# Small attention's heads and the chunk factors on 32-row tiles of the array, in place of full-height matmuls with masked keys

### Which function is being tuned?

```python
# attention A, per batch and head; kc, vc: 8 chunks of 64 keys
w = softmax(einsum('bhqd,bhckd->bhcqk', q, kc) * 64 ** -0.5)
chunk_out = einsum('bhcqk,bhckd->bhcqd', w, vc)
sum_w = w.sum(-1, keepdims=True)
out = (chunk_out * sum_w).sum(2) / (sum_w.sum(2) + 1e-09)
# attention B, per batch and head of 8
attn = softmax(einsum('bhnd,bhmd->bhnm', q, k) / sqrt(8))
y = einsum('bhnm,bhmd->bhnd', attn, v)
```

### What does the change do?

PB, SB and BC take 32 rows of each operand in place of 128. The two matmuls of a ring tile used to be the same head at two tiles of keys or queries that share the rows; in SB and BC they are now two heads in two different groups of 32 rows, and in PB they are one tile of queries for two heads. The tile's place in eB, eA and maxB is changed to match. GpSimd's masked copies KBj and the semaphore for them are gone, PB waits for KB itself, and the constant that the masked copies added moves into the key's constant column and a bias of the copy into HB. Order, number and shape (128 x 512) of the results of the matmuls stay as they were.

```diff
-    for j in range(HG):
-        c[:, k + 4 + j] = r // 32 == j
-        c[:, k + 8 + j] = r == 32 * j
+    c[:, k + 2] += r % 32 == 0
+    c[:, k + 4] = r % 32 == 0
...
-        KBj = sb("KBj", [P, HG, SEQ], F32R)
...
-            def keys_b(count):
-
-                pool.wait_ge(s_pset, N_PSET)
-                pool.wait_ge(s_KB, count)
-                for j in range(HG):
-                    g.tensor_scalar(KBj[:, j, :], KB[:].bitcast(F32), col(4 + j), col(8 + j), ALU.mult,
-                                    ALU.add).then_inc(s_KBj, 1)
...
-                        s.activation(eB[:, j, :, :], t, ACT.Exp, scale=SCALE_B).then_inc(s_eB, 1)
+                        s.activation(eB[:, 2 * (j % 2):2 * (j % 2) + 2, j // 2, :], t, ACT.Exp, scale=SCALE_B).then_inc(s_eB, 1)
...
-                        s.copy(HB[:], t).then_inc(s_HB, 1)
+                        s.activation(HB[:], t, ACT.Identity, bias=col(4)).then_inc(s_HB, 1)
...
                         if (j, h) == (0, 0):
                             pe.wait_ge(s_QB, it + 1)
-                        if h == 0:
-                            pe.wait_ge(s_KBj, it * 4 + (j + 1))
+                            pe.wait_ge(s_KB, it + 1)
                         for q in range(2):
-                            k = 2 * h + q
-                            mm = t.matmul(tile[:, q, :], QB[:, k * P:(k + 1) * P], KBj[:, j, :], start=True, stop=True)
+                            rows = slice(32 * (2 * h + q), 32 * (2 * h + q) + 32)
+                            mm = t.matmul(tile[:, q, :], QB[rows, j * P:(j + 1) * P], KB[rows, :], start=True, stop=True)
...
+                        kt = 2 * h + j % 2
                         for q in range(2):
-                            mm = t.matmul(tile[:, q, :], spread[:, KT * j + 2 * h + q, :], cfl[:], start=True, stop=True)
+                            head = 2 * (j // 2) + q
+                            rows = slice(32 * head, 32 * head + 32)
+                            mm = t.matmul(tile[:, q, :], spread[rows, KT * head + kt, :], cfl[rows, :], start=True, stop=True)
...
+                        kt = 2 * h + j // 2
                         for q in range(2):
-                            kt = 2 * h + q
-                            mm = t.matmul(tile[:, q, :], KBj[:, j, kt * P:(kt + 1) * P], QB[:], start=True, stop=True)
+                            head = 2 * (j % 2) + q
+                            rows = slice(32 * head, 32 * head + 32)
+                            mm = t.matmul(tile[:, q, :], KB[rows, kt * P:(kt + 1) * P], QB[rows, :], start=True, stop=True)
...
-                        v.tensor_reduce(maxB[:, 2 * h:2 * h + 2, 32 * j:32 * j + 1], t, AX_X, ALU.max).then_inc(s_maxB, 1)
+                        top = maxB[:, j, :].rearrange("p (h m) -> p h m", m=32)
+                        v.tensor_reduce(top[:, 2 * h:2 * h + 2, 0:1], t, AX_X, ALU.max).then_inc(s_maxB, 1)
...
-                        e = eA[:, j, 2 * h:2 * h + 2, :]
+                        e = eA[:, 2 * (j // 2):2 * (j // 2) + 2, 2 * h + j % 2, :]
```

More of the change, by code:

```diff
@@ L268, in build @@
         s_QB = sem("QB_ready")
-        s_KBj = sem("KBj_ready")
         s_maxA = sem("maxA_taken")
@@ L495, in body @@
                     copy_wA((it + 2) % GROUPS)
-                    keys_b(it + 2)
             pool.wait_ge(s_zt0, 1)
@@ L506, in _ @@
             copy_wA(1)
-            keys_b(1)
             pool.wait_ge(s_vc, 4)
```

### What did one profiled run look like?

The page is one execution under the profiler, slowest core; times in us unless marked ns, Lnnn a source line. Parts: engine busy times, 40 slices in busy tenths (PEclk is TensorE's granted clock), DMA queues, the critical chain, the costliest instruction groups (busy, mean ns, idle before and its releaser), DMA issues.

```text
span 1146.7 us, 14971 instructions
## 1 busy us (share of the span) xinstructions
PE 983.8 (86%) x4934; PEld 549.9 (48%) x4935; DVE 741.9 (65%) x973; ACT 563.0 (49%) x726; POOL 187.4 (16%) x304
## 2 busy tenths in 40 slices
PE   2799999999999999999999999999998317834883
PEld 2554545545454545545454545545453315623562
DVE  5767677776867677776867677776864502322675
ACT  3464737364555747374555647474644111212542
POOL 6010201101010202101010102111010061132234
PEclk9799999999999999999999999999999658976998
DMA  7000000000000000000000000000000430010000
GB/s 191 1 1 1 0 0 0 0 0 0 0 0 0 0 0 0 0 0 0 0 0 0 0 0 0 0 0 0 0 1 1 149 89 18 18 39 17 9 9 18
DMA packets 18611, 16.11 MB, mean 14 GB/s; under 512 B 2435, under 2 KB 15238, under 8 KB 18598
## 3 DMA queue, kind: packets, MB, share of 16 engines
q1 hardware_dynamic: 15030, 11.28, 3.4%
q0 software_dynamic: 1552, 3.74, 1.1%
q10 hardware_dynamic: 2016, 0.93, 0.3%
HBM read 10.70 MB, written 5.24 MB: 14 GB/s over the span
## 4 chain that ended last, share of the span: by engine, by line
PE 73%; DVE 9%; issue 6%; ACT 6%; POOL 3%; DMA 2%; SPq 1%; ACTq 0%; DVEq 0%; POOLq 0%; PEldq 0%
PE ps L881 10%; PE ps L822 6%; PE ps L890 6%; PE ps L832 5%; PE ps L823 5%; PE ps L863 5%; PE ps L921 5%; PE ps L897 4%; PE ps L841 3%; PE ps L903 3%; PE ps L911 2%; PE ps L937 2%; PE ps L982 2%; ACT eB L630 2%; PE ps L996 2%
## 5 line engine op out<-in xcount | busy, mean ns | idle before, releaser
L1164 DVE TENSOR_REDUCE maxA<-ps 128x16 bf16<-128x1024 f32 x128 | 156.5, 1222 | 62.6 <-PE ps L921 62.1
L1161 DVE TENSOR_REDUCE maxB<-ps 128x2 bf16<-128x1024 f32 x128 | 156.0, 1230 | 55.4 <-PE ps L832 55.0
L1169 DVE TENSOR_TENSOR eA<-eA,ps 128x1024 f32<-128x1024 f32 x128 | 152.7, 1217 | 22.4 <-PE ps L890 20.8
L627 ACT ACTIVATE eA<-ps 128x1024 f32<-128x1024 f32 x128 | 129.8, 1026 | 64.0 <-PE ps L823 63.9
L630 ACT ACTIVATE eB<-ps 128x1024 f32<-128x1024 f32 x128 | 122.9, 1027 | 12.3 <-PE ps L897 12.3
L881 PE MATMUL ps<-eA,VA 128*64 128x512 f32 x512 | 123.8, 605 | 0.0
L475 POOL TENSOR_SCALAR KBj<-KB,cst 128x512 fp32r<-128x512 f32 x64 | 48.5, 773 | 453.3 <-DVE KB L1200 453.3
L822 PE MATMUL ps<-QA,KAh 128*128 128x512 f32 x256 | 107.8, 421 | 1.6 <-DVE QB L1202 1.6
L823 PE MATMUL ps<-QS,KS 96*128 96x512 f32 x256 | 101.7, 397 | 0.0
L890 PE MATMUL ps<-cfl,spread 128*128 128x512 f32 x256 | 92.4, 452 | 4.9 <-DVE maxA L1164 4.4
L897 PE MATMUL ps<-QB,KBj 128*128 128x512 f32 x256 | 84.9, 425 | 13.3 <-DVE KS L1187 9.2
(11 more groups left out here) (212 smaller groups left out, 1448.4 us busy)
## 6 DMA issues: line engine op xcount, KB each, us to landing
eA<-in_L_ffn_w_dram SPq DMA_DIRECT2D x2, 1024.0 KB, 7.7
by_expert<-cw POOLq DMA_DIRECT2D x1, 1536.0 KB, 8.8
v_all<-by_expert SPq DMA_DIRECT2D x3, 512.0 KB, 5.4
expert_out<-eB SPq DMA_DIRECT2D x6, 256.0 KB, 2.3
acc<-_attn_hidden_states_dram SPq DMA_DIRECT2D x4, 256.0 KB, 6.1
out_dram<-acc SPq DMA_DIRECT2D x4, 256.0 KB, 2.3
cst<-in_constants_dram ACTq DMA_DIRECT2D x1, 512.0 KB, 4.4
eB<-in_L_attn_w_q_dram SPq DMA_DIRECT2D x1, 512.0 KB
```

The source lines that it names most:

```text
L627: s.activation(eA[:, j, 2 * h:2 * h + 2, :], t, ACT.Exp, scale=SCALE_A).then_inc(s_eA, 1)
L1161: v.tensor_reduce(maxB[:, 2 * h:2 * h + 2, 32 * j:32 * j + 1], t, AX_X, ALU.max).then_inc(s_maxB, 1)
L1164: v.tensor_reduce(maxA[:, 2 * h:2 * h + 2, j, 64:64 + NCH], t.rearrange("p q (c k) -> p q c k", c=NCH), AX_X, ALU.max).then_inc(s_maxA, 1)
L1169: v.tensor_tensor(e, e, t, ALU.mult).then_inc(s_wts, 1)
```

### How long did it take before?

| what | value |
|---|---|
| time, median of 3 runs | 1148.71 us (1148.52 to 1151.1) |
| span of the profiled execution | 1146.7 us |
| TensorE matmul busy | 983.8 us, 86% |
| VectorE busy | 741.9 us, 65% |
| ScalarE busy | 563.0 us, 49% |
| GpSimd busy | 187.4 us, 16% |
| TensorE's share of the chain that ended last | 73% |
| mean granted TensorE clock | 0.949 |

### Did it help?

Run time went up by 4.1%.

The changed kernel takes 1194.3 us (1190.98 to 1204.07) where the kernel before takes 1148.62 us: 1.0412 times as long, 95% interval 1.038 to 1.0444. That is slower, and above the range of the prediction. The profiled execution, which spans 1202.3 us, is the longest of the four that were timed; the medians differ by 45.7 us.

What follows compares the result with a forecast made beforehand. The prediction took TensorE to bound the loop: 88 us saved by 32-row pairs streaming together, less 78 us for changes of the array's shape, left a gain of about 10 us, hence 1139 us, range 1085 to 1168 us.

Steps and rivals of the forecast that it cites:

- TensorE was costed at full clock: Whole loop: TensorE busy 743 of 760 us at full granted clock; new matmuls priced from that trace.
- 0.23 us per matmul: Full-height pairs on TensorE: 0.46 us from one start to the next, so 0.23 us per matmul.
- a saving on TensorE moves the end almost one to one: Loop: TensorE bounds it, so what the change saves or adds there moves the end almost equally.
- concurrency: 24 pairs a turn: two 32-row matmuls in different row groups stream together, saving about 0.23 us a pair, 88 us in sixteen turns.
- the cost of a shape: Where 32-row pairs meet other work: 27 new array-shape changes a turn at 0.18 us, 4.9 us a turn, 78 us in all.
- The gain of 10 us that was forecast: Whole kernel: 88 us saved by streaming pairs less 78 us for shape changes leaves about 10 us.
- 760 us for fifteen turns: Profile window of the loop before the change: read as fifteen turns, about 50.7 us each.
- The way to the slower side: Leaving 128-column row tiles drains longer, 0.23 us a change: 99 us against 88, about 1160 us; chance of slower 0.35.

### Why was the prediction wrong?

**The main cause of the loss is TensorE's granted clock.** With the change the clock falls from 2.4 to 1.2 GHz in each turn of the loop. In the turn that was cut into stretches it fell amid the pairs of BC (the spread of the chunk factors), soon after those of SB (the scores of the small attention that go to the exponential), and came back some 7 us later. The stretch there, from the second VB to the first VA, ran at 0.54 of full speed and took 5.86 us in place of 3.43 us; a whole turn took 54.6 us in place of 52.0 us. Eight extra full-height matmuls a turn, in TensorE's waits, kept the clock at full speed and the turn at 51.75 us in the profiled execution, and the whole kernel at 1152.46 us in place of 1194.3 us. So the clock costs about 2.9 us in each steady turn, more in the first turns, and 42 us in all; the changed work itself costs next to nothing (ratio with the extra matmuls 1.002, interval 0.9995 to 1.0046).

**The step that failed: TensorE was costed at full clock after the change as before it.** The forecast took 0.23 us per matmul at the full clock that the trace of before showed, and priced the 32-row work by its length and its changes of shape alone; its sum has no term for the clock. But the clock went with what TensorE did. With SB alone changed the clock fell in 13 of 15 turns and the kernel took 1177.49 us; with all changed but SB the clock held in all turns of the profiled execution and the kernel took 1147.99 us. SB's stretch also has most of TensorE's waits, but these were not needed for the fall: when the extra eight matmuls a turn ran over 32 rows in place of 128, TensorE stood still for 0.4 us in a turn, less than the 1.1 us before the change, the clock still fell in 12 of 15 turns, and the kernel took 1190.99 us. Nor were 32 rows enough by themselves, as PB (the row maxima) and BC on 32 rows let the clock hold. That the full-height work left in the stretch of SB decides would fit all these runs, but no run shows it by itself. The Trainium skill's page "TensorE: Matmul & The Clock Gate", in "A second HAM failure mode: psum-queue depth-cycling", tells of a kernel whose short idle times between groups of matmuls let the clock go up and down. Here filling the waits with 32-row matmuls did not stop it, so idle time alone does not explain this case.

**A second step failed: that a saving on TensorE moves the end almost one to one.** For SB it did not. With SB alone changed, a turn at full clock takes 51.97 us, as before. TensorE gets through the SB tiles sooner and then waits for VectorE to free ring slots: its wait on the subtraction that makes KS went from 0.6 to 1.2 us a turn, and its waits in all from 1.1 to 1.9 us, while it was busy for 0.8 us less.

**What held: concurrency and the cost of a shape.** Two 32-row matmuls stream together: four of them, in two pairs, took 0.60 us in place of 1.17 us. A pair goes from start to next start in 0.43 us beside a change of shape, where a full-height pair took 0.55 to 0.58 us. The forecast of 0.18 us per change gave BC (six changes, eight pairs at 0.23 us saved) -0.76 us a turn, and BC alone measured -0.65 us (51.32 in place of 51.97 us; 1142.47 us in all). PB, whose lone pairs stand between SA tiles (14 changes), was to lose 0.68 us by the same prices, and lost 0.36 us a turn. Worked back from these two, with 0.23 us saved a pair, a change of shape cost 0.20 us in BC and 0.16 us in PB by this estimate, on both sides of the 0.18 us of the forecast. The Trainium skill's page "TensorEngine Tiling (Array Packing)", in "Key Properties", says that a change of the tiling mode drains TensorE; the spacing of the pairs here agrees, at about 0.09 us going in and 0.1 us or more coming out. The three parts at full clock, +0.36, 0 and -0.65 us, give -0.29 us a turn; all three together with the clock held gave -0.22 us. The gain of 10 us that was forecast would have been about 4 us by that estimate, in sixteen turns at a held clock; no run showed it, as the one with the clock held also carried the extra matmuls. The forecast took 760 us for fifteen turns and so 50.7 us for a turn, which took 51.98 us; its sums are by the pair and the change, and do not hang on that.

**The way to the slower side was named wrongly.** It was put down to shape changes that cost 0.23 us each. With the eight extra full-height matmuls, which held the clock, the kernel had all those changes, and its time, 1152.46 us, was that of the kernel before within the noise (ratio 1.002).

What stays open: why the first six turns of the profiled execution lose more than the later ones, why the clock falls in some turns and not in others of the same program, and how the 32-row work and the waits share in the fall for SB: SB on 32 rows brings both, and no run has SB on 32 rows without the extra waits and without extra matmuls. The runs show that filling with full-height work or putting SB back ends the fall, and that filling with 32-row work does not.

### What carries over to other kernels?

Before a matmul is cut to a quarter of the array, ask what else keeps TensorE's clock up in that stretch: a saving of a few tenths of a microsecond is lost ten times over if the clock falls for 7 us. Take row tiles where the pairs stand together or beside work that changes the shape anyway and where nobody makes TensorE wait next (BC here, -0.7% by itself), leave them out where a consumer paces the stretch (SB), and read the granted clock by stretch after every such change, first of all. If the clock is the loss, a few full-height matmuls in the waits, whose results nobody reads, can show it: here they took the time from 1194.3 to 1152.46 us.

### What did the runs show of the hardware?

- A TensorE that is busy is not enough for the full clock. With 0.4 us of waits in a turn of 55 us and 32-row matmuls in the gaps, the granted clock still fell (0.94 over the turn); with the same matmuls over 128 rows it stayed at 1.00 in all 15 turns.
- One program, with SB alone changed, ran the same turn in 51.97, about 53.5 and about 54.7 us, with the clock at 1.00, 0.97 and 0.94. With the extra 32-row matmuls the turns fell into three such groups too: about 51.7, 53.4 and 54.9 us, at the same three clocks.
- At full clock, eight pairs on 32 rows gained 0.65 us a turn where they brought six changes of the array's shape (BC), and lost 0.36 us where they brought 14 (PB).
